# A four-layer transformer kernel: inverse softmax totals spread by small DMA transfers instead of a selector matmul, maxima turned in one fp32r pass, three weight slots

**Profiler page.** How to read it: one execution, slowest core, us unless ns; L and a number is a source line. 1 busy time by engine, 2 the same in 40 slices (tenths; PEclk the granted TensorE clock), 3 DMA queues, 4 the chain that set the end, 5 groups by cost and what they waited for, 6 DMA issues and landing times. The chain is left out here.

```text
span 2630.7 us, 38426 instructions
## 1 busy us (share of the span) xinstructions
PE 2164.1 (82%) x11900; PEld 1523.2 (58%) x11900; DVE 1781.1 (68%) x3566; ACT 1305.8 (50%) x2392; POOL 1035.3 (39%) x1853
## 2 busy tenths in 40 slices
PE   6699999995998799999599996489769999996052
PEld 5355555553776488888467774268546666665051
DVE  3476777665998477777499995569746766663333
ACT  3466666653787344444355554345546666653030
POOL 0566565652221433333122210034146666661415
PEclk8799999996999799999699997689879999996586
DMA  3000000001110000000121100034100000000072
GB/s 112 24 9 9 11 9 9 9 1 66 65 56 9 8 5 4 4 4 1 42 69 54 34 17 3 4 120 150 61 21 11 11 11 11 11 4 1 30 210 65
DMA packets 81289, 88.94 MB, mean 34 GB/s; under 512 B 16028, under 2 KB 64727, under 8 KB 80983
## 3 DMA queue, kind: packets, MB, share of 16 engines
q1 hardware_dynamic: 77816, 78.79, 9.6%
q0 software_dynamic: 3328, 8.33, 1.0%
HBM read 75.34 MB, written 11.80 MB: 33 GB/s over the span
## 5 line engine op out<-in xcount | busy, mean ns | idle before, releaser
L751 ACT ACTIVATE probs_t<-p_ps 128x512 f32<-128x512 f32 (+3 forms) x512 | 264.6, 518 | 215.2 <-PE p_ps L644 198.4
L802 DVE TENSOR_REDUCE neg_max<-s_ps 128x1 f32<-128x512 f32 (+3 forms) x512 | 295.7, 578 | 57.2 <-PE s_ps L627 32.1
L1872 DVE TENSOR_TENSOR a_low_e<-weighed_e,a_high_e 128x512 fp32r<-128x512 f32 (+1 forms) x324 | 269.5, 832 | 0.3
L655 PE MATMUL o_ps<-probs_t,v 128*64 128x512 f32 (+3 forms) x1024 | 234.8, 537 | 3.3 <-POOL probs_t L546 2.4
L79 PE MATMUL up_ps<-h_high_e,w_high_e 128*128 128x512 f32 (+1 forms) x520 | 209.6, 403 | 19.4 <-DVE h_low_e L1896 19.2
L1813 ACT CAST a_high_e<-weighed_e 128x512 fp32r<-128x512 f32 (+1 forms) x324 | 199.2, 615 | 51.6 <-DVE weighed_e L1867 50.1
L640 PE MATMUL p_ps<-q_parts,k_parts_a 128*128 128x512 f32 (+3 forms) x512 | 224.3, 438 | 0.5 <-ACT probs_t L751 0.4
L1245 ACT ACTIVATE probs_t<-p_ps 128x512 f32<-128x512 f32 (+3 forms) x256 | 111.3, 437 | 218.9 <-PE p_ps L1109 218.9
L1599 POOL TENSOR_TENSOR w_high_e<-w_slot_e,zeros 128x256 fp32r<-128x256 f32 (+3 forms) x49 | 74.6, 1523 | 365.3 <-PE up_ps L81 213.1
L81 PE MATMUL up_ps<-h_high_e,w_low_e 128*128 128x512 f32 (+1 forms) x520 | 206.8, 398 | 0.0
L80 PE MATMUL up_ps<-h_low_e,w_high_e 128*128 128x512 f32 (+1 forms) x520 | 206.6, 397 | 0.0
(11 more groups left out here) (317 smaller groups left out, 5407.4 us busy)
## 6 DMA issues: line engine op xcount, KB each, us to landing
g_slot_e<-g_rows SPq DMA_DIRECT2D x66, 512.0 KB, 3.8
wq_slot<-l_wq SPq DMA_DIRECT2D x80, 64.0 KB, 1.8
slots_in<-zeros SPq DMA_DIRECT2D x8, 512.0 KB, 7.4
wk_slot<-l_wk SPq DMA_DIRECT2D x64, 64.0 KB, 2.0
w_slot_e<-l_w SPq DMA_DIRECT2D x16, 256.0 KB, 2.9
se_xb<-slots_in SPq DMA_DIRECT2D x16, 256.0 KB, 3.1
se_w<-l_w SPq DMA_DIRECT2D x16, 256.0 KB, 3.5
slots_out<-se_y POOLq DMA_DIRECT2D x16, 256.0 KB, 3.2
```

The lines of the kernel that those rows point to most:

```text
L655: mm = pe.matmul(o_ps[half(h), seen(c)], core.v[:, batch(g) * Q + c, f:f + DV], pt[:, j % 4, c, seen(c)], start=c == 0, stop=c == Q - 1, s ...
L751: act.activation(pt[:, j % 4, i, seen(i)], p_ps[:, i % 2, seen(i)], ACT.Exp).then_inc(probs.sem, 1)
L802: dve.tensor_reduce(nm[:, j % 2, i:i + 1], s_ps[:, i % 2, 0:keys(i)], AX_X, ALU.max, negate=True)\
L1872: dve.tensor_tensor(a_lo[:, u % 4, :], a_f[:, u % 4, :], a_hi[:, u % 4, :].bitcast(F32), ALU.subtract)\
```

**Starting point.**

| what | value |
|---|---|
| time, median of 3 runs | 2640.38 us (2634.82 to 2642.32) |
| the profiled execution | 2632.71 us, its span 2630.7 us |
| TensorE busy over the span | 2164.1 us (82%) |
| VectorE, ScalarE, GpSimd busy | 1781.1, 1305.8, 1035.3 us |
| layer 0 attention, 300 to 400 us: PE, DVE, ACT, POOL busy | 97.40, 70.61, 63.05, 59.60 us; PE clock 1.00 |
| layer 3 attention, 2050 to 2150 us: the same | 95.03, 68.20, 62.74, 66.71 us; PE clock 1.00 |
| groups ended between 200 and 500 us (layer 0) | 20 |

**Computes.**

```python
q = (h @ Wq).reshape(b, s, 16, 64)
k = (h @ Wk).reshape(b, s, 16, 64)
v = (h @ Wv).reshape(b, s, 16, 64)
scores = einsum('bqhd,bkhd->bhqk', q, k) / 8        # layer 3: causal mask
attn = softmax(scores, axis=-1)
out = einsum('bhqk,bkhd->bqhd', attn, v).reshape(b, s, 1024)
x = x + gate * (out @ Wo + bo)
```

**Change tried.** The selector matrix, the four selector matmuls, the copy by ScalarE and the tile `spread` are gone. Instead SyncE issues eight DMA transfers per group, each of which reads one row of 128 inverse totals in SBUF and writes it to 64 partitions of `rzb`. `totals` stands before the product with the values (it stood after the second block of scores), and the reciprocal stands before the window's first maximum (it stood behind it). The maxima are rounded to fp32r as they are written, and turned by an fp32r identity. Query and key weights have three slots in place of two; the waits and semaphore totals follow.

```diff
-    QR = 5
+    QR, WS = 5, 3
-    wslot = [signal(core, "weights_slot0"), signal(core, "weights_slot1")]
+    wslot = [signal(core, f"weights_slot{n}") for n in range(WS)]
-        wq_s, wk_s = tmp("wq_slot", [P, 2, P]), tmp("wk_slot", [P, 2, P])
+        wq_s, wk_s = tmp("wq_slot", [P, WS, P]), tmp("wk_slot", [P, WS, P])
-        nm = tmp("neg_max", [P, 2, Q])
+        nm = tmp("neg_max", [P, 2, Q], F32R)
+        ident_r = tmp("ident_r", [P, P], F32R)
-        yg = core.h[:, 2 * S:3 * S].rearrange("p (q d) -> p q d", q=Q)
+        yg = core.h[:, 3 * S:4 * S].rearrange("p (q d) -> p q d", q=Q)
         rzb = core.h[:, 2 * S:3 * S]
-        more_sums = core.h[:, 0:S], core.h[:, 3 * S:4 * S]
+        more_sums = core.h[:, 0:S], core.h[:, S:2 * S]
-        spread = core.h[:, S:2 * S].rearrange("p (q d) -> p q d", q=Q)
...
             @block.sync
+                def spread_totals(g):
+                    sp.wait_ge(*z_inverse(g + 1))
+                    if g:
+                        sp.wait_ge(*ctx_made(g))
+                    for c in range(Q):
+                        for h in range(2):
+                            row = 32 * c + 16 * h
+                            sp.dma_start(rzb[half(h), c * P:(c + 1) * P], rz[row:row + 1, :].unsqueeze(1).broadcast_to([1, DV, P]))\
+                              .then_inc(z_spread.sem, 16)
+
+                for g in range(WS):
+                    load(g)
...
-                for g in range(2, NG):
-                    sp.wait_ge(*w_split(g - 1))
-                    load(g)
+                sp.wait_ge(*w_split(1))
+                load(3)
+                for g in range(NG):
+                    if g + 4 < NG:
+                        sp.wait_ge(*w_split(g + 2))
+                        load(g + 4)
+                    spread_totals(g)
...
                 def turn_max(j):
-                    pe.matmul(turned, nm[:, j % 2, :], core.ident[:], start=True, stop=True).then_inc(max_turned.sem, 1)
+                    pe.matmul(turned, nm[:, j % 2, :], ident_r[:], start=True, stop=True).then_inc(max_turned.sem, 1)
...
                 def totals(g):
                     pe.wait_ge(*z_summed(2 * g + 2))
-                    pe.wait_ge(*ctx_made(g))
+                    pe.wait_ge(*z_inverse(g))
...
-                def spread_totals(g):
-                    pe.wait_ge(*z_inverse(g + 1))
-                    for c in range(Q):
-                        mm = pe.matmul(z_ps[:, c * P:(c + 1) * P], spread[:, c, :], rz[:], start=True, stop=True)
-                    mm.then_inc(z_spread.sem, 1)
...
                     if has_t:
                         turn_max(j - 1)
+                    if has_v and chunk:
+                        totals(g)
                     if has_v:
                         times_v(g, chunk)
                     if has_t:
                         scores_t(j - 1, 0)
                     if j < NJ:
                         scores(j, 1)
-                    if has_v and chunk:
-                        totals(g)
...
-                    if has_v and chunk:
-                        spread_totals(g)
...
-                def copy_totals(g):
-                    act.wait_ge(*z_spread(g + 1))
...
-                    act.copy(rzb, z_ps[:]).then_inc(z_copied.sem, 1)
...
                 def invert(g):
                     dve.wait_ge(*z_full(g + 1))
+                    if g:
+                        dve.wait_ge(*z_spread(128 * g))
                     dve.reciprocal(rz[:], z_ps[:, 0:P]).then_inc(z_inverse.sem, 1)
 
                 def normalise(g):
-                    dve.wait_ge(*z_copied(g + 1))
+                    dve.wait_ge(*z_spread(128 * (g + 1)))
                     dve.wait_ge(*o_full(g + 1))
...
                     if 1 <= j <= NJ:
                         place_max(j - 1)
+                    if ends:
+                        invert(g)
                     for i in range(Q):
                         if i == 3 and ends:
                             normalise(g)
                         if j < NJ:
                             maxima(j, i)
...
-                        if i == 0 and ends:
-                            invert(g)
```

More of the change, by code:

```diff
@@ L464, in wide_attention @@
     NG, NJ = B * G, B * HEADS
-    QR = 5
+    QR, WS = 5, 3
     (loaded, x_biased, bo_gated, q_full, k_full, q_high, k_high, q_made, k_made, s_full, neg_max, max_turned, max_placed,
-     probs_full, probs, masked, z_step, z_summed, z_full, z_inverse, z_spread, z_copied, o_full, ctx_made, y_full, y_gated, x_added,
+     probs_full, probs, masked, z_step, z_summed, z_full, z_inverse, z_spread, o_full, ctx_made, y_full, y_gated, x_added,
      w_high, w_split, cleared) = (signal(core, n) for n in (
          "loaded", "x_biased", "bo_gated", "q_full", "k_full", "q_high", "k_high", "q_made", "k_made", "s_full", "neg_max",
-         "max_turned", "max_placed", "probs_full", "probs", "masked", "z_step", "z_summed", "z_full", "z_inverse", "z_spread", "z_copied", "o_full",
+         "max_turned", "max_placed", "probs_full", "probs", "masked", "z_step", "z_summed", "z_full", "z_inverse", "z_spread", "o_full",
          "ctx_made", "y_full", "y_gated", "x_added", "w_high", "w_split", "b_cleared"))
-    wslot = [signal(core, "weights_slot0"), signal(core, "weights_slot1")]
-    CLEARS = 9
+    wslot = [signal(core, f"weights_slot{n}") for n in range(WS)]
+    CLEARS = 8
     Z_STEPS = Q if causal else Q - 1
@@ L512, in load @@
                 def load(g):
[L513 to L517, removed]
+                    sp.dma_start(wq_s[:, g % WS, :], wq[in_batch(g), :, :]).then_inc(wslot[g % WS].sem, 16)
+                    sp.dma_start(wk_s[:, g % WS, :], wk[in_batch(g), :, :]).then_inc(wslot[g % WS].sem, 16)
+                def spread_totals(g):
[9 more added lines that the diff above has]
+                    load(g)
                 sp.dma_start(wo_sb[:], wo.rearrange("g f n -> f g n")).then_inc(loaded.sem, 16)
                 sp.dma_start(bo_sb[:], bo.broadcast_to([P, P])).then_inc(loaded.sem, 16)
-                for g in range(2, NG):
-                    sp.wait_ge(*w_split(g - 1))
-                    load(g)
+                sp.wait_ge(*w_split(1))
[5 more added lines that the diff above has]
+                    spread_totals(g)
             @block.gpsimd
@@ L526, in split @@
                 def split(g):
-                    s = g % 2
-                    pool.wait_ge(*wslot[s](32 * (g // 2) + 32))
+                    s, r = g % 2, g % WS
+                    pool.wait_ge(*wslot[r](32 * (g // WS) + 32))
                     if g >= 2:
@@ L531, in split @@
                     for m, w in enumerate((wq_s, wk_s)):
-                        last = pool.tensor_tensor(w_hi[:, s, m, :], w[:, s, :], core.zeros[:, 0:P], ALU.add)
+                        last = pool.tensor_tensor(w_hi[:, s, m, :], w[:, r, :], core.zeros[:, 0:P], ALU.add)
                     last.then_inc(w_high.sem, 1)
@@ L535, in split @@
                     for m, w in enumerate((wq_s, wk_s)):
-                        last = pool.tensor_tensor(w_lo[:, s, m, :], w[:, s, :], w_hi[:, s, m, :].bitcast(F32),
+                        last = pool.tensor_tensor(w_lo[:, s, m, :], w[:, r, :], w_hi[:, s, m, :].bitcast(F32),
                                                   ALU.subtract)
@@ L572, in _ @@
                 split(1)
-                pool.memset(spread, 0.0).then_inc(cleared.sem, 1)
+                pool.tensor_tensor(ident_r[:], core.ident[:], core.zeros[:, 0:P], ALU.add).then_inc(cleared.sem, 1)
                 pool.memset(to_rows[:], 0.0).then_inc(cleared.sem, 1)
                 pool.wait_ge(*cleared(2))
[L576 to L579, removed]
                 for h in range(2):
@@ L584, in _ @@
                 for h in range(2):
-                    pool.wait_ge(*cleared(7 + h))
+                    pool.wait_ge(*cleared(6 + h))
                     pool.memset(k_b[max_rows(h), h::2, :].bitcast(F32), 1.0).then_inc(cleared.sem, 1)
@@ L770, in window @@
                     if 1 <= j <= NJ:
-                        for i in range(3):
+                        for i in range(Q):
                             exps(j - 1, i)
[L773 to L776, removed]
                 act.wait_ge(*cleared(CLEARS))
@@ L783, in _ @@
                     high_of_k(h, other).then_inc(k_high.sem, 1)
-                for j in range(NJ + 4):
+                for j in range(NJ + 1):
                     window(j)
@@ L858, in _ @@
                 add_to_x(B - 1)
-    stage_ends(core, loaded=32, weights_slot0=16 * NG, weights_slot1=16 * NG, x_biased=B, bo_gated=B, q_full=NG, k_full=NG,
+    stage_ends(core, loaded=32, **{f"weights_slot{n}": 32 * len(range(n, NG, WS)) for n in range(WS)}, x_biased=B, bo_gated=B, q_full=NG, k_full=NG,
                q_high=NJ, k_high=NJ, q_made=NJ, k_made=NJ, s_full=NJ * Q, neg_max=NJ * Q, max_turned=NJ, max_placed=NJ,
```

(2 more changed lines are left out.)

**Forecast.** TensorE sets the pace, but waits for the spread on VectorE's ordered path: groups grow 0.4 us in layer 0 and 1.7 us in layer 3, times 32 each +13 and +54 us, scaled down slightly to 2695 us, range 2630 to 2755.

**Effect.** The kernel now needs 11.0% more time.

The changed kernel takes 2931.66 us (median of 4 runs, 2924.90 to 2933.91) against 2639.93 us before (4 runs): 1.110 times the time, 95% interval 1.108 to 1.113. It is 292 us slower; the forecast was 2695 us, 55 us slower. Its profiled execution has a span of 2923.3 us and a mean granted TensorE clock of 0.848, before 0.902.

A forecast was written before the change was run, and what follows sets the result against it.

The forecast's parts named there:

- TensorE's saved work: Selector product, fp32/fp32r changes, totals and turned maxima off TensorE: 1.6 us per group, about 100 us if nothing else waits.
- VectorE's order: Where a group ends, VectorE normalises before the last maximum, which the next turn needs; turns go from 8.3 to 8.7 us apart.
- the other window: A group's window without the transfer chain, taken as 6.75 us in layer 0 and 6.5 us in layer 3.
- the landing: Last of eight SyncE transfers per group lands 7.3 us behind the first turn: 2.0 to invert, 3.3 issuing, 2.0 landing.
- the saved selector product: Selector product that spread the inverse totals, removed from TensorE: about 0.8 us per group, plus some 0.3 us for fp32/fp32r changes.
- 67 us before it rounded down: Loss over 32 groups per layer: +13 us in layer 0, +54 us in layer 3, then scaled down a little.
- The way to the other side: Small transfers land within about 3 us of the reciprocal, nobody waits: about 2550 us; chance of being faster 0.17.

**Why the prediction was right in direction and too small in size.**

**The main cause.** The eight transfers that spread the inverse totals land about 7.2 us after the first is issued, VectorE waits for them ahead of the window's last maximum, and TensorE waits for that maximum. VectorE waited 271 us in all at the product with the context, 4.2 us on average in each of 64 groups (23 us in all in the kernel before), and behind the waits TensorE ran for some microseconds at half its clock (granted clock 0.50). With everything of the change but the transfers the kernel took 2593 us, faster than before (2636 us beside it); with the transfers it takes 2932 us. With the same eight transfers begun a window earlier it took 2646 us. So the loss comes neither from their traffic nor from the rest of the change, but from the place of their landing in the order of VectorE. The Trainium skill has the remedy among the rules for kernel authors of its page "DMA: Bandwidth & Descriptors": issue a transfer early, compute, and wait late. The run with the earlier start agrees with it, 285 us better.

**Right: TensorE's saved work would buy nothing, and VectorE's order is the path.** The forecast said that the product with the context precedes the last maximum, that the next turned maximum needs that one, and that layer 3, with its shorter blocks, would lose more. Measured, a group grew by 3.7 us in layer 0 and by 5.3 us in layer 3. That it forecast a loss for layer 0 at all was in part luck: it took 15.0 us for a group before, from 20 groups ended in 300 us, where product to product gives 15.5 us, and its 15.4 us after the change would have been no loss against that. In layer 3 its sum used 6.5 us for the other window, although it had just estimated 6.8 us.

**Mis-sized: the landing.** The forecast put the last landing 7.3 us behind the first turned maximum: 2.0 us until the totals are inverted, 3.3 us to the last issue, 2.0 us to land. It took issue and landing from the weight loads, at 0.43 and 2.0 us, and rounded its sum down because transfers of 32 KB might be quicker than these of 64 KB. They were slower: the transfers that read one SBUF row and write it to 64 partitions measured 0.6 us an issue and 2.7 us to land. In a group of layer 0 the first was issued 1.85 us behind the turned maximum and the product began another 7.2 us later, 9.0 us in all. The window became 10.4 us in layer 0 and 10.6 us in layer 3, and not 8.7 us. With four transfers a group in place of eight the product stood 2.0 us nearer to the first issue. The page "DMA: Bandwidth & Descriptors" of the Trainium skill, in the section on the anatomy of one DMA, gives each transfer a nearly constant 2.0 us, mostly completion, for the path issued by GpSimd; the 2.7 us here, on SyncE's queue and for 32 KB, is above that, and the measured figure decides.

**Left out: TensorE's clock.** The forecast took the other window of a group as 6.75 us in layer 0 and 6.5 us in layer 3, at full clock, and put nothing for the clock. In the trace of the changed kernel, behind 3.5 us of idle TensorE, the granted clock was 0.50, the 1.2 GHz level, for about 6 us, and the windows like it took 8.8 us on average in layer 0 and 8.3 us in layer 3. With the idle time filled by matmuls that compute nothing of use, while VectorE waited as long as before (273 us), the clock was 1.00 in layer 0 and 0.97 in layer 3, such a window of layer 0 took 6.8 us, and the kernel was 111 us faster, at 2821 us. The page "TensorE: Matmul & The Clock Gate" of the Trainium skill describes, under how the oscillation bites in real kernels, a matmul loop that waits for transfers and then runs throttled; this trace agrees with it, group by group.

**The sum as it should have been.** Per group of layer 0 and of layer 3, the kernel with the rest of the change alone took 14.9 and 12.9 us; with the transfers and the wait for them, as the kernel with the filled idle time shows it, 17.5 and 17.1 us; with the low clock too, 19.2 and 18.9 us. Times 32: about 218 us of wait (2.6 + 4.2 us a group, net of what the saved selector product gives back) and about 114 us of clock (1.74 + 1.84), less the 42 us that the rest of the change gains. That gives 290 us, and 292 were measured. The forecast had 67 us before it rounded down: its window was too short by 1.7 us a group, 109 us in 64 groups, and it had none of the 111 us of the clock.

**The way to the other side, transfers that nobody waits for.** The forecast put it at 2550 us, with a chance of 0.17 of being faster. It needed a landing within about 3 us of the reciprocal; measured were 7.2 us. The one earlier placement that was run did not reach it either: begun a window earlier, the transfers still kept VectorE waiting 1.4 us a group, and the kernel took 2646 us (one run), no faster than the kernel before and 53 us above the one with the selector product and the rest of the change.

**What stays open.** Whether the issues alone or also the bytes set the landing: the run with four transfers took both away. Nor is it shown why the row transfers issue and land more slowly than the weight loads: size, source and target all differ. What the saved selector product is worth by itself (the forecast: most of 100 us) wasn't run alone. A spread by fewer and larger transfers wasn't tried, nor was an issue from two engines.

**What to carry to other kernels.**

Before a short on-chip product is replaced by transfers, add up issue times their number plus one landing, from rows of transfers of the same kind, and compare that with the time until the first engine that works in order needs the result. If that doesn't fit, the start has to move earlier first. And where the sum leaves TensorE idle for a few microseconds, price the work behind the idle time at the lower clock as well: here it added half again to the cost of the waiting.

**What the runs showed of the hardware.**

- A transfer of 32 KB that reads one SBUF row and writes it to 64 partitions took a median of 0.6 us of SyncE's queue and 2.7 us to land (512 transfers); with four such transfers in a row in place of eight it was 0.6 and 3.3 us. The weight loads of 64 KB in the kernel before took 0.33 and 1.8 us (line 513) and 0.43 and 2.0 us (line 514). The smaller transfer wasn't quicker, but its source and target differ too. In the changed kernel the load right behind the eight took 0.58 and 2.3 us, where the kernel before had 0.33 and 1.8 us for it.
- With 1.5 us of idle TensorE per group (four transfers, layer 0) the granted clock stayed at 1.00. With 3.5 us per group (eight transfers, layer 0) it fell to 0.50 for about 6 us and was 0.85 to 0.88 over the stage.
- In layer 3, with its shorter matmuls, the clock was below 1.00 at less idle time: with 1.7 us per group on average (the same eight transfers begun a window earlier; 27.2 us over 16 groups, none above 2.4 us) the clock was 0.94 from 2100 to 2350 us, and with 2.7 us (four transfers) 0.82.
- A turned maximum in one fp32r pass has a record of 0.22 us at full clock, where the two fp32 passes had 0.38 us in all.
